# A recommendation tower on one core: prologue loads, the last kept sum and the first MLP block put in another order

### What is the reference?

```
e = stack([tbl_f[ids[:, f]] for f in range(39)], axis=1)     # (2048, 39, 16)
x0 = xk = e
for W, b in ((w0, b0), (w1, b1), (w2, b2)):                  # 128 maps each
    z = relu(einsum('bhd,bkd,hks->bsd', x0, xk, W) + b[None, :, None])
    # layers 0, 1: half of the maps is the next xk, the other half is output
    # layer 2: all 128 maps are output
logit = sum(concat(outputs, axis=1), axis=-1)                # (2048, 256)
h = concat([logit, dense_ctx], axis=1)
h = maximum(h @ W_top1 + b_top1, 0)
h = maximum(h @ W_top2 + b_top2, 0)
y = h @ W_top3
```

### What does the change do?

Three places change. In the prologue the store and the rotations of chunk 0 no longer wait for `w_lo`; the replication of chunk 0 waits for `w_lo` and for the last rotation to land, and goes through the pairs from 0 to 9, where it began with 7 to 9; the store and the rotations of chunk 1 are issued by ScalarE, and SyncE waits for that store ahead of the next replication, whose pairs 7 to 9 wait for chunk 0's layer-1 products. In the last chunk `keep` stands ahead of the third product of layer 2, where it stood ahead of the sixth. In the MLP's first block the four matmuls on the dense features come after all sixteen on the logits, and the wait for their low parts moves with them. `GATHER_PLACE` is 3, so the line that names it changes nothing.

```diff
+LAST_KEEP_PLACE = 2
...
             def replicate(n, parity):
                 c = n - 1
-                for j in list(range(HEAD2, I1)) + list(range(HEAD2)):
+                start = isinstance(n, int) and n == 0
+                for j in range(I1) if start else list(range(HEAD2, I1)) + list(range(HEAD2)):
...
+                    if isinstance(n, int) and n == 1 and j >= HEAD2:
+                        sp.wait_ge(s_prod, upto(c, at(c, 1, j)))
                         sp.nop(nofuse=True)
...
-            sp.wait_ge(s_wlo, 1)
             store_rows(sp, 0, 0)
             rotations(sp, 0, 0)
+            sp.wait_ge(s_wlo, 1)
+            sp.wait_ge(s_rot, 16)
             replicate(0, 0)
-            store_rows(sp, 1, 1)
-            rotations(sp, 1, 1)
+            sp.wait_ge(s_store, 32 * 2)
             step(0, 0)
...
-                start, summed = 3, SUM_PLACE
+                start, summed = GATHER_PLACE, SUM_PLACE
...
+                keep_place = at(c, 2, 0) + (LAST_KEEP_PLACE if items is LAST_ITEMS else KEEP_PLACE)
                 for k, (layer, j, kind) in enumerate(items):
-                    if k == at(c, 2, 0) + KEEP_PLACE and items is not FIRST_ITEMS:
+                    if k == keep_place and items is not FIRST_ITEMS:
...
-                    if k == ROT_PLACE and more and not first:
+                    if k == ROT_PLACE and more:
                         rotations(act, c + 1, (q + 1) % 2)
...
             stack_copy(1)
+            store_rows(act, 1, 1)
...
-            pe.wait_ge(s_dense_lo, 2)
...
+            def dense(m, cols):
+                nc.tensor.matmul(ps_h1[m], wt1d_st[:, P * m:P * (m + 1)], dense_st[:, cols], start=False,
+                                 stop=True).then_inc(s_h1, 1)
...
-                    nc.tensor.matmul(ps_h1[m], wt1d_st[:, ms], dense_st[:, cols], start=False, stop=True) \
-                        .then_inc(s_h1, 1)
+                    if not start:
+                        dense(m, cols)
+                if start:
+                    pe.wait_ge(s_dense_lo, 2)
+                    for m in range(M1):
+                        dense(m, cols)
```

More of the change, by code:

```diff
@@ L389, in replicate @@
                 c = n - 1
-                for j in list(range(HEAD2, I1)) + list(range(HEAD2)):
+                start = isinstance(n, int) and n == 0
+                for j in range(I1) if start else list(range(HEAD2, I1)) + list(range(HEAD2)):
                     if (not isinstance(n, int) or n > 0) and (2, j) in [x[:2] for x in items_of(c)]:
                         sp.wait_ge(s_prod, upto(c, at(c, 2, j)))
+                        sp.nop(nofuse=True)
+                    if isinstance(n, int) and n == 1 and j >= HEAD2:
+                        sp.wait_ge(s_prod, upto(c, at(c, 1, j)))
                         sp.nop(nofuse=True)
```

### Where does the old version spend its time?

The page is one execution under the profiler, slowest core; times in us unless marked ns, Lnnn a source line. Parts: engine busy times, 40 slices in busy tenths (PEclk is TensorE's granted clock), DMA queues, the critical chain, the costliest instruction groups (busy, mean ns, idle before and its releaser), DMA issues.

```text
span 2444.0 us, 35439 instructions
## 1 busy us (share of the span) xinstructions
PE 2348.0 (96%) x8280; PEld 1538.0 (63%) x8280; DVE 2256.9 (92%) x2137; ACT 1376.4 (56%) x1520; POOL 2081.5 (85%) x1364
## 2 busy tenths in 40 slices
PE   0699999999999999999999999999999999999989
PEld 0366666666666666666666666666666666666656
DVE  0599999999999999999999999999999999999982
ACT  1355555656555565655556565555656555565555
POOL 7599889899999998998999899989989999976660
PEclk9899999999999999999999999999999999999999
DMA  2767767767766776776676667767767766776640
GB/s 67 207 199 208 193 188 209 206 197 208 206 200 190 211 202 195 207 204 200 190 210 203 189 212 209 190 192 212 203 194 210 208 200 188 209 202 194 203 123 0
DMA packets 166936, 466.71 MB, mean 191 GB/s; under 512 B 53483, under 2 KB 67947, under 8 KB 159258
## 3 DMA queue, kind: packets, MB, share of 16 engines
q1 hardware_dynamic: 133850, 349.03, 52.1%
q10 hardware_dynamic: 13020, 111.62, 11.8%
q0 software_dynamic: 19968, 5.15, 2.6%
HBM read 455.78 MB, written 9.84 MB: 191 GB/s over the span
## 4 chain that ended last, share of the span: by engine, by line
PE 81%; POOL 6%; issue 5%; DVE 4%; SPq 2%; DMA 2%; ACT 1%; DVEq 0%; ACTq 0%; POOLq 0%
PE ps_z L852 32%; PE ps_z L894 29%; PE ps_z L868 17%; POOL emb L486 3%; POOL lo L347 2%; SPq L405 2%; DMA x0rep<-x0rows 2%; DVE prod L618 1%; PE ps_x L844 1%; DVE prod L598 1%; DVE ps_v L618 1%; ACT hi L746 1%; DVE lo L347 0%; PE ps_z L984 0%; PE ps_z L949 0%
## 5 line engine op out<-in xcount | busy, mean ns | idle before, releaser
L347 POOL TENSOR_TENSOR lo<-prod,hi 128x1024 fp32r<-128x1024 f32 x576 | 1375.5, 2399 | 145.9 <-ACT hi L746 104.2
L618 DVE TENSOR_TENSOR prod<-x0rep,maps 128x1024 f32<-128x1024 f32 x896 | 1063.0, 1214 | 20.4 <-DMA x0rep<-x0rows 16.1
L852 PE MATMUL ps_z<-prod,w_sb 128*128 128x512 f32 (+1 forms) x2176 | 1010.1, 594 | 12.5 <-DVE prod L598 12.5
L746 ACT ACTIVATE hi<-prod 128x1024 fp32r<-128x1024 f32 x576 | 610.2, 1059 | 468.8 <-DVE prod L618 452.1
L894 PE MATMUL ps_z<-hi,w_lo 128*128 128x512 f32 x1792 | 763.8, 426 | 14.2 <-ACT hi L746 7.8
L486 POOL DMA_INDIRECT emb<-tbl,ids_sb x624 | 597.0, 957 | 143.8 <-issue 123.7
L894 PE MATMUL ps_z<-hi,w_hi 128*128 128x512 f32 x1792 | 709.4, 396 | 0.0
L868 PE MATMUL ps_z<-lo,w_hi 128*128 128x512 f32 x1792 | 691.9, 467 | 8.2 <-DVE lo L347 4.4
L852 PEld LDWEIGHTS ps_z<-prod,w_sb 128*128 128x128 f32 (+1 forms) x2176 | 412.2, 190 | 362.8 <-issue 307.2
L746 ACT ACTIVATE hi<-ps_v 128x1024 fp32r<-128x1024 f32 x384 | 392.8, 1023 | 243.1 <-DVE ps_v L618 230.2
L618 DVE TENSOR_TENSOR ps_v<-x0rep,maps 128x1024 f32<-128x1024 f32 x384 | 470.4, 1225 | 39.1 <-DVE hi L350 12.2
(11 more groups left out here) (70 smaller groups left out, 604.5 us busy)
## 6 DMA issues: line engine op xcount, KB each, us to landing
x0rep<-x0rows SPq DMA_DIRECT2D x640, 256.0 KB, 3.2
x0rep<-x0rows SPq DMA_DIRECT2D x1280, 128.0 KB, 3.3
x0rot<-x0rows ACTq DMA_DIRECT2D x62, 1638.0 KB
emb<-tbl,ids_sb POOLq DMA_INDIRECT x624, 4.0
x0rows<-x0stack ACTq DMA_DIRECT2D x62, 78.0 KB
x0rows<-x0stack ACTq DMA_DIRECT2D x62, 42.0 KB
x0rep<-w_split SPq DMA_DIRECT2D x1, 1920.0 KB, 7.8
logits<-logit SPq DMA_DIRECT2D x15, 128.0 KB
```

The lines of the kernel that those rows point to most:

```text
L347: op(low, product, high.bitcast(F32), ALU.subtract).then_inc(done, 1)
L618: nc.vector.tensor_tensor(out, pair(parity, j), twice(maps), ALU.mult) \
L746: nc.scalar.activation(hi[:, split_slot(q, c, k, HIS), :, :], product_of(q, c, k), ACT.Copy).then_inc(s_hi, 1)
L852: last = nc.tensor.matmul(z[:, :], w[0:rows, tile, :], x[0:rows, i, :], start=first and i == 0, stop=final and i == len(tiles) - 1)
```

### How long did it take before?

| what | us |
|---|---|
| median of 3 runs (2440.56 to 2444.78) | 2443.02 |
| the profiled execution's own time | 2445.76 |
| its span | 2444.0 |
| TensorE busy | 2348.0 (96%) |
| VectorE busy | 2256.9 (92%) |
| GpSimd busy | 2081.5 (85%) |
| ScalarE busy | 1376.4 (56%) |
| first layer-0 product of VectorE starts at | 65.14 |
| first layer-1 product of VectorE starts at | 81.07 |
| first matmul of the MLP starts at | 2382.71 |

### What was expected?

The prediction took a chain of waits through TensorE, 96% busy between prologue and MLP, as the bound, so gains at the ends reach the end time. Tail about 5 us plus prologue 4, about 9: 2434 us, range 2428 to 2440.

### Faster or slower?

Run time stayed within half a per cent, down by 0.34%.

The change took 2437.61 us (median of 7 runs) against 2444.78 us for the kernel before (7 runs): ratio 0.9966, 95% interval 0.9953 to 0.9979, or some 8.3 us of 2444.78 (5 to 11.5); the two medians themselves are 7.17 us apart. The profiled execution took 2439.02 us, its span is 2437.2.

A forecast was written before the change was run, and what follows sets the result against it.

The forecast's parts named there:

- The kept sum: Last chunk: moving this VectorE sum up cuts TensorE's idle time from 4.91 to about 0.8 us, a gain of 4.1.
- TensorE's lag: Last chunk: expected to hide VectorE's later products slipping by about 0.5 us, so the last contraction ends near 2376.
- The wait of the MLP: MLP start: TensorE's 2.66 us wait for the dense features' low parts goes; about 1.5 us is lost at the first rectifications.
- The reload: Ahead of the MLP: issued at 2366.31 and 8.3 us long, it lands near 2375, just early enough.
- The sum for the tail: Last chunk and MLP start together: 4.1 + 2.7 - 1.5, about 5 us gained.
- The prologue: Chunk 0 start: rotations first and alone, then pair 0, start the first layer-1 product some 7 us earlier; 4 kept.
- the 4 us: Prologue: part of the 7 us kept because the bytes are the same, taken at the wait that ended at 105.14.
- The case for no gain: Prologue: ScalarE blocks on the second store, roundings come late, 6 us lost; tail gains only 3: 2446 us; slower 0.05.

### Why was the prediction right about the sum and the tail, and where the prologue missed?

The forecast was 2434 us, in a range of 2428 to 2440, 9 off the 2443.02 of the three runs known then; the kernel took 2437.61, by the ratio some 8.3 less than the kernel before. The main cause of the gain is the tail, the last chunk and the MLP's first block, where the two edits at the end took away waits of TensorE: from the contraction ahead of the kept sum to the MLP's first output matmul it became 5.2 us shorter. The kernel before with the two edits at the end, and its old prologue, took 2438.94 us, 0.9973 of before (0.9958 to 0.9988), with that stretch at 33.34 us; the new prologue alone took 0.9993 (0.9979 to 1.0007), with the stretch at 38.68. The whole change took 0.9966. That the total came so near to 9 us is in part luck: the prologue gave less than half of what it was to give, and the loop between the ends varies by more than the difference.

**The kept sum.** The claim was that TensorE's idle time ahead of the last layer 2 falls from 4.91 to about 0.8 us, and that the last contraction ends 4.1 earlier. It fell to 0.84, and the contraction ended 4.06 earlier, reckoned from the contraction ahead of the kept sum. That VectorE's later products would hide behind TensorE's lag was not quite so: in the stretch from the kept sum to the MLP TensorE was busy 15.28 of 15.90 us after and 16.03 of 16.10 before. The granted clock there went from 0.90 to 1.00, so the work itself became shorter, and this was spent on waits, such as one of 0.38 us for a remainder from GpSimd. The two about cancel; that the full 4.1 came out is in so far luck.

**The wait of the MLP.** The claim was that 2.66 us of waiting go and about 1.5 come back, because the first rectifications must wait for all logit matmuls. The MLP's first matmul followed the last contraction without a marked wait, and its second layer waited 1.54 us. From the last contraction to the second layer it became 1.20 us shorter, with this edit alone as with both. The reload, forecast to be just early enough, landed at 2373.2 and the matmuls began at 2374.61.

**The two as separate terms.** The sum for the tail, about 5 us, came out: the stretch from the contraction ahead of the kept sum to the MLP's first output matmul went from 38.51 to 33.32 us. Each term was measured at its own place too, 4.06 and 1.20 us, with its edit alone as with both. But neither edit alone shortened the whole stretch by as much: the kept sum moved alone left 36.26, the dense matmuls moved alone 38.44; together they left 33.32 to 33.34 in the three profiles that had both. What the forecast has no term for is TensorE's clock. With the kept sum moved alone, a wait of 2.85 us was left ahead of the MLP; after it the granted clock was 0.83 over the next 9.5 us, and the first four logit matmuls took 3.55 us in place of 1.96. With the dense matmuls moved alone, the wait of 4.91 us was left, and behind it the clock was 0.84 over 16.9 us, against 0.90 over 16.1 in the kernel before, which has the same wait; this 1.06 us lies ahead of the edit and is a difference between executions. With both edits the clock was 1.00 from the kept sum to the output. How much a wait costs differs from run to run: the kernel before, and the new prologue alone, ran their MLP at 1.00 after 2.66 us of waiting. So what is shown is that the clock fell behind every wait of 4.91 us and behind the one of 2.85, and not in the profiles with neither; how much of that loss belongs to each edit, from one profile each, is not.

**The prologue.** Here a step failed. The claim was that with the rotations first and alone the first layer-1 product starts 7 us earlier, and that 4 us of it remain because the bytes are the same. The first half nearly held: that product started 5.0 us earlier in the pair of profiles compared (76.09 against 81.07), and 6.2 on average over all profiles of the two prologues (76.02 and 76.09 against 81.07 to 82.97). The mis-sized term is the 4 us: at the first layer-2 product 1.94 were left in the pair compared. Even that is at the edge of what a profile can say: the old prologue came to that product at 111.23, 111.67, 111.75 and 109.33 us in four profiles, the new one at 109.29 and 109.57. The mean difference is 1.6 us, against a scatter of 2.4 in the old one, and the early 109.33 is in part TensorE's clock: 0.75 in the contractions ahead of it, where the other three had 0.50.

What the step left out is that the rotations alone leave the DMA engines partly idle. They took 11.0 and 10.6 us from issue to the last product's start, against 11.4 to 13.4 with pairs beside them, but in that time 159 and 165 GB/s were moved and not 204 to 217. The pairs, begun 7 us later (70.56 in place of 63.60), were not done when the second rotations were issued among them at 83.75, and pair 8 arrived 7.75 us after VectorE was ready for it. The last product that waited for one of these transfers started at 100.76 in place of 102.73, 1.97 us earlier; most of that, 1.46, is how much earlier the first rotations were issued (59.54 against 61.00), no longer waiting for `w_lo`. That the order itself gave next to nothing is read from these rows, not tested alone. With the wait for the last rotation taken out, and the rest of the change kept, the DMA engines moved 204 GB/s in those 11 us, the wait for pair 8 was gone, and the first layer-2 product started at 103.55. So the wait for the rotations ate most of what the new order could give; how much through the later pairs and how much through the second rotations, which without it were issued later (89.83), isn't separated. That kernel took 0.9956 of before (0.9938 to 0.9974), which overlaps the change's interval, so the further gain in total time is seen in the trace and not proven by the times.

**What was feared.** The case for no gain had ScalarE block on the second store. ScalarE did spend 2.1 us issuing it, from 77.41, and its first rounding began at 79.55, 2.2 us after the product it rounds; but the pairs came late enough to set the pace after that.

The loop between the two ends differed by up to 13 us among profiles (2246.01 to 2258.97) with the same instructions. In the pair of profiles compared the spans differ by 6.8 us: 1.22 up to the contraction ahead of the kept sum (2358.01 against 2356.79), 5.19 in the tail and 0.39 behind the first output matmul. That is inside the interval of the whole (5 to 11.5 us); what lies between 6.8 and 8.3 isn't explained by more than that scatter.

### What carries over to other kernels?

Measure a chain of waits on TensorE as a whole: two waits of a few us, one behind the other, can be worth more removed together than one at a time, because each that is left can also slow the work behind it (here 5.19 us against 2.25 and 0.07). Read each edit at its own place as well, as the clock can hide it in the whole. Before you make one group of transfers wait for another, look at what the first group moves alone: if it leaves the DMA engines partly unused, the order can cost what it was to save. And where the loop varies by more than the edit is worth, compare stretches between two marks of the trace, not spans.

### What did the runs show of the hardware?

The clock. After the wait of 4.91 us in the kernel before, TensorE's split matmuls of 512 columns (`hi` by `w_hi` and `w_lo`) started 0.43 us apart for a time, at a granted clock of 0.53 over 3.3 us, and 0.23 us apart later, at 1.00: the two levels of 1.2 and 2.4 GHz. After 2.85 us, with the kept sum moved alone, it was 0.50 over 2.7 us; after the 0.84 us that the change leaves it stayed at 1.00. The Trainium skill, "TensorE: Matmul & The Clock Gate", Part 1, tells of these two levels and of a clock that activity releases; the rows here agree. That waits of 2.66 us were followed by the full clock in two profiles and one of 2.85 us by the lower in another was not expected.

Rotations on the DMA engines. Three transfers into 117 partitions, with no pairs beside them, moved 159 GB/s at a DMA share of 0.63 (GpSimd's small gathers included), while the pairs into 128 partitions moved 241 at 0.88. The Trainium skill, "DMA: Bandwidth & Descriptors", section "Why a DMA increments its semaphore by 16 and not by 1", says that a DMA uses the largest number of engines up to 16 that divides the slowest dimension on both sides; for 117 partitions and 39 rows that is 13, an estimate from that page. No run here shows which engines were used.

VectorE and GpSimd side by side. In the change the MLP's low parts are made while GpSimd adds the lane sums; before, GpSimd was done with them. In the timeline, the kernel before, then the change:

```profile
2376.95 0.74 POOL L502 TENSOR_TENSOR lanesum<-lanesum,direct 128x256 f32<-128x256 f32 x1
...
2379.35 3.00 DVE L676 TENSOR_TENSOR hi<-x0rot,hi 16x2048 fp32r<-16x2048 f32 x2 [5.98 <-ACT hi L798]
```

```profile
2373.74 3.52 DVE L682 TENSOR_TENSOR hi<-x0rot,hi 16x2048 fp32r<-16x2048 f32 x2 [2.25 <-ACT hi L805]
2373.95 2.77 POOL L507 TENSOR_TENSOR lanesum<-lanesum,direct 128x256 f32<-128x256 f32 x1
```

The same lane sum took 2.77 us in place of 0.74 (the profile's lengths on GpSimd are rough), and the two subtractions of VectorE 3.52 in place of 3.00. The Trainium skill, "GPSIMD Engine Reference", section "Specifications", states that GpSimd's SBUF interfaces are shared with VectorE, with contention from VectorE's instructions that have two SBUF inputs; these have two, and the rows agree. Here it cost nothing, since TensorE was still at the logit matmuls. With the kept sum moved alone the two subtractions took 3.53 us as well, and there TensorE waited for them (2.85 us).
